# Two-sided edge scores as 32-row column tiles on the unmasked 160 columns, and a new order of steps

## The chip, the cores and the metric

One Trainium2 chip; the program runs on all 8 of its cores, each on its own eighth of the batch, with no exchange between them. The metric is the device time, in microseconds, of the slowest core. Lower is better.

## The reference, cut to what matters

64 graphs of 128 nodes with 384 features, 8 graphs per core. A two-layer graph network with masked two-sided scores, a residual and layer norm, then a 12-head attention with the adjacency as bias, and again residual and layer norm. What the change touches is `u`: of each pair of nodes only one of the two products is used, the left one on and above the diagonal, the right one below it.

```python
adj_tri = jnp.triu(adj, k=1)
diag_mask = jnp.triu(adj, k=0) - adj_tri
h = hidden_state
for l in range(2):
    m_left = jnp.einsum('bsh,oh->bso', h, W_left[l])
    m_right = jnp.einsum('bsh,oh->bso', h, W_right[l])
    u_left = jnp.einsum('bih,bjh->bij', h, m_left) / temper
    u_right = jnp.einsum('bih,bjh->bij', h, m_right) / temper
    u = u_left * adj_tri + u_left * diag_mask + u_right * jnp.swapaxes(adj_tri, 1, 2)
    delta_exp_u = jnp.exp(u) * adj
    attention = delta_exp_u / (jnp.sum(delta_exp_u, axis=2, keepdims=True) + 1e-10)
    ctx = jnp.matmul(attention, jnp.einsum('bsh,oh->bso', h, W_lin[l]) + b_lin[l])
    h = jax.nn.relu(_layer_norm(ctx, ln_a[l], ln_b[l]))
x = _layernorm(x + h)
x = _layernorm(x + multi_head_attention(x, adj))
```

## The kernel before

**Numbers.** Every f32 matrix product of weights or activations is made of f16 halves: an operand is split into a high half (ACT copies it to f16) and a low half (DVE or POOL subtracts), and a product takes three terms, high by high, high by low, low by high. With 384 features in three chunks of 128 that makes nine products per result. Products of probabilities, contexts and transposes stay f32.

**Steps.** Each core's 8 graphs go through a list of named steps; the sides `m`, and `qk`, are made for two graphs (a pair) at once. For layer 0: `load_xT`, `x_hi`, `x_lo`, then `m0_0`, `m0_1`, `m0_2` (one per output chunk, 18 products each of 128x256: three terms, three chunks, two sides), their copies `m_hi0_c` (ACT) and `m_lo0_c` (DVE), `lin0` (nine products of 384 columns), `u0` (the scores), `mask0` (DVE multiplies the scores by `side_mask`), `side0` (POOL adds the two sides), `exp0` (ACT), `att0` (POOL), `ctx0` (two f32 product records), its statistics (`bn_ctx0`, `aggr_ctx0`, `root_ctx0`, ...), `norm0`, `zT`, `relu`, `h_hi`, `h_lo`. Layer 1 repeats this with index 1. Then come `gain`, `sum`, `x1`, `xT`, `qk0` to `qk2`, `direct` (head scores, 36 products of 32 rows by 128 columns), `scores`, `probs`, `p_scale`, `pT`, `p_copy`, `v`, `oT` (12 heads, each a 128x32 stationary tile, that write four groups of 32 partitions), `y`, `add`, statistics, `result`, `store`.

**The scores before.** `sidesT` holds, per chunk, side, graph of the pair and node. `u_product` (from L536) makes nine products per graph and layer, each with 128 nodes of `actT` as stationary operand and 2 x 128 columns of `sidesT` moving (both sides, two runs), all 256 columns accumulated in one PSUM bank. `mask` reads 256 columns of that bank. There are 8 graphs x 2 layers = 16 such steps per core. Helper `split_product` (L457 is its matmul) serves nearly all f16 products, so its line stands for many steps; they are told apart by tile names.

**The order.** `TIMETABLE` is one list of `graph:step` entries. `run` gives each engine its own steps out of it, in that order; so does SP with its DMA issues. The list also fixes which of the 8 PSUM banks a step gets (`plan_banks`) and the count that each semaphore wait asks for (`Signal`). Nothing is reordered at run time except that an engine waits for its semaphores. Weights come in 14 parts (`load_w0` to `load_w13`), are scaled and split by `w_hi` (ACT, L655) and `w_lo` (DVE, L785): parts 0 and 1 are the two sides of `m0_0`, 2 is `m0_1`, 3 is `m0_2`, 4 is `lin0`, 5 to 7 are layer 1's sides, 8 is `lin1`, 9 to 11 are `qk`, 12 and 13 are `v` and `y`.

**Unused code.** `LATE = ()`: functions for "late" graphs (`o_third`, `late_y_product`, and others) are never called. Only `ident_scaled`, a constant that they would use, is still filled by POOL at the start.

Of the kernel before, what the change touches and what calls it, by code (L numbers as in the profile page):

```python
# [49 lines left out]
1:lin1 3:aggr_ctx0 0:w_lo6 0:h_lo 2:root_ctx0 0:m1_0 1:load_x 3:root_ctx0 3:spread0 0:m1_1 3:scale0 3:shift_ctx0  # L50
2:spread0 0:w_hi10 5:load_xT 2:scale0 2:shift_ctx0 1:lin_bias1 3:norm0 0:m_hi1_0 2:norm0 0:w_lo9 0:m1_2 0:m_hi1_1
4:load_xT 0:m_lo1_0 0:m_hi1_2 3:zT 0:w_lo10 0:lin1 0:m_lo1_1 3:relu 0:m_lo1_2 2:zT 3:h_hi 2:relu 1:u1 3:h_lo 2:h_hi 0:u1
1:mask1 2:h_lo 1:edge_bias 4:x_hi 0:lin_bias1 3:lin1 0:mask1 0:side1 0:w_hi12 0:exp1 2:m1_0 1:side1 1:exp1 0:att1 0:ctx1
0:bn_ctx1 0:w_hi13 2:m1_1 1:att1 0:aggr_ctx1 2:load_x 0:root_ctx1 0:w_lo11 0:spread1 2:m_hi1_0 1:ctx1 2:m1_2 4:load_adj
2:edge_bias 2:m_lo1_0 2:m_hi1_1 4:x_lo 5:x_hi 1:bn_ctx1 0:scale1 1:aggr_ctx1 3:load_x 0:shift_ctx1 4:masks 0:load_x
2:m_lo1_1 1:root_ctx1 1:spread1 2:m_hi1_2 1:scale1 1:shift_ctx1 3:lin_bias1 2:m_lo1_2 2:lin1 5:x_lo 2:u1 7:load_xT
5:load_adj 1:norm1 3:u1 6:load_xT 3:mask1 4:m0_0 4:m0_1 0:norm1 1:gain 7:x_hi 4:m0_2 1:sum 6:x_hi 2:lin_bias1 4:m_hi0_0
4:m_hi0_1 4:m_lo0_0 4:m_lo0_1 4:lin0 5:masks 2:mask1 1:bn_sum 4:m_hi0_2 0:gain 3:side1 1:aggr_sum 0:sum 4:m_lo0_2
1:var_sum 0:bn_sum 5:u0 0:aggr_sum 7:x_lo 3:exp1 6:x_lo 2:side1 1:root_sum 3:att1 4:u0 3:ctx1 5:mask0 0:var_sum 2:exp1
5:side0 2:att1 4:mask0 0:root_sum 5:lin0 1:x1 2:ctx1 4:side0 0:x1 0:xT 3:bn_ctx1 0:xT_hi 1:xT 3:aggr_ctx1 6:m0_0  # L60
4:lin_bias0 5:exp0 5:lin_bias0 5:att0 2:bn_ctx1 3:root_ctx1 4:exp0 2:aggr_ctx1 4:load_x 1:xT_hi 0:w_lo13 5:ctx0 1:xT_lo
3:spread1 6:m0_1 3:scale1 0:xT_lo 2:root_ctx1 6:load_adj 4:att0 4:ctx0 6:m_hi0_0 0:qk0 5:bn_ctx0 6:m_hi0_1 3:shift_ctx1
5:aggr_ctx0 3:norm1 4:bn_ctx0 2:spread1 4:aggr_ctx0 2:scale1 5:root_ctx0 4:root_ctx0 0:qk_hi0 0:qk1 0:w_lo12 5:spread0
4:spread0 5:scale0 0:qk_hi1 4:scale0 4:shift_ctx0 5:shift_ctx0 2:shift_ctx1 0:qk2 2:norm1 6:m0_2 6:m_lo0_0 3:gain
4:norm0 6:masks 0:qk_hi2 0:qk_lo0 4:zT 6:m_lo0_1 3:sum 7:load_adj 5:norm0 6:m_hi0_2 0:qk_lo1 3:bn_sum 7:masks 0:qk_lo2
5:zT 4:relu 1:direct 3:aggr_sum 5:relu 6:m_lo0_2 2:gain 1:scores0 5:h_hi 1:scores1 5:h_lo 1:scores2 7:u0 2:sum 7:lin0
3:var_sum 4:h_hi 6:u0 0:direct 2:bn_sum 6:mask0 1:min 1:live 1:probs0 2:aggr_sum 4:h_lo 2:var_sum 6:side0 7:mask0 4:m1_0
6:exp0 0:scores0 5:load_x 1:probs1 6:lin0 7:side0 7:lin_bias0 4:m_hi1_0 0:scores1 7:exp0 1:probs2 6:lin_bias0 4:m1_1
6:load_x 4:m1_2 2:root_sum 7:att0 6:att0 4:m_hi1_1 7:ctx0 0:scores2 0:probs0 3:root_sum 3:x1 4:m_lo1_0 2:x1 2:xT
# [1109 lines left out]
```

## Time and profile before

| what | value |
|---|---|
| median of 3 runs | 195.26 us (194.72 to 195.41) |
| the profiled execution, its own time | 193.51 us |
| its span on the slowest core (core 3), first to last instruction | 191.8 us |
| spans of the eight cores | 190.4 to 191.8 us |
| granted TensorE clock, mean of a core | 0.991 to 0.999 |
| busy: PE, PEld (weight loads), DVE, ACT, POOL | 94%, 73%, 77%, 63%, 56% of the span |
| share of the chain that ended last: PE, DVE, DMA, POOL | 64%, 10%, 7%, 6% |

Matmuls are pipelined: a 128x256 product is shown for 0.27 us, while the next one starts 0.11 us after it. So a share of busy time says little of PE; the distance between starts is its cost. Durations below come from the one profiled execution, on core 3. In a timeline row the first number is the start, the second the time from the first start to the last end of the instructions merged into the row, xN their number.

### The profile page before, as it was taken

How to read it: one execution, taken by the hardware profiler on the slowest of the kernel's cores; microseconds unless marked ns; L12 is line 12 of the kernel's file. 1: busy time of each engine (PE TensorE's matmuls, PEld its weight loads, DVE VectorE, ACT ScalarE, POOL GpSimd, SP SyncE). 2: the span in 40 equal slices, each digit the busy share in tenths (PEclk: the TensorE clock that was granted, in tenths of full speed). 3: DMA queues.
4: the chain of work that ended last, by engine and by line, in shares of the span. 5: the costliest groups of instructions: out<-in, count | busy, mean ns of one | idle time of the engine just before them, and what ended most of it. 6: DMA issues, size and time to landing. Idle time of an engine off the chain costs nothing.

```text
span 191.8 us, 5126 instructions; the slowest of 8 cores (190.4 to 191.8 us)
## 1 busy us (share of the span) xinstructions
...
## 2 busy tenths in 40 slices
...
GB/s 122 256 257 223 301 290 286 123 65 5 78 140 5 5 116 15 3 0 5 82 3 0 0 5 2 0 3 0 3 0 5 2 3 0 3 0 5 44 164 123
...
## 3 DMA queue, kind: packets, MB, share of 16 engines
...
## 4 chain that ended last, share of the span: by engine, by line
PE 64%; DVE 10%; DMA 7%; POOL 6%; SPq 4%; ACT 4%; issue 3%; POOLq 0%; DVEq 0%
PE psum L457 48%; DMA scores_or_probsT<-weights_dram 7%; PE psum L555 6%; PE psum L607 5%; PE psum L621 3%; DVE z L913 2%; POOL attT L1053 2%; SPq L409 2%; PE psum L465 2%; SPq L412 1%; DVE bn L919 1%; DVE scores_or_probsT L933 1%; ACT input_or_hT L708 1%; POOL z L1084 1%; SPq L396 1%
## 5 line engine op out<-in xcount | busy, mean ns | idle before, releaser
L457 PE MATMUL psum<-actT_hi,w_sides_hi 128*128 128x256 f16 x144 | 39.3, 273 | 1.6 <-POOL actT_lo L1036 0.9
L457 PE MATMUL psum<-actT_lo,w_sides_hi 128*128 128x256 f16 x144 | 39.2, 273 | 0.0
L457 PE MATMUL psum<-actT_hi,w_sides_lo 128*128 128x256 f16 x144 | 39.2, 273 | 0.0
L728 ACT ACTIVATE probs<-scores_or_probsT,minus_max 128x128 f32<-128x128 f32 x96 | 37.1, 390 | 1.0 <-DVE minus_max L933 1.0
L1098 POOL TENSOR_TENSOR probs<-probs,prob_scale 128x512 f32<-128x512 f32 x24 | 25.4, 1078 | 12.0 <-DVE prob_scale L966 11.8
L660 ACT ACTIVATE sidesT_hi<-psum 128x512 f16<-128x512 f32 x24 | 14.1, 591 | 17.1 <-PE psum L457 17.1
L933 DVE CUSTOM_DVE_ANT_0 scores_or_probsT<-psum,edge_bias 128x128 f32<-128x128 f32 x96 | 21.5, 285 | 1.1 <-PE psum L596 1.1
L457 PE MATMUL psum<-x1T_hi,w_sides_hi 128*128 128x256 f16 x72 | 19.6, 273 | 0.0
L457 PE MATMUL psum<-x1T_hi,w_sides_lo 128*128 128x256 f16 x72 | 19.6, 273 | 0.0
L457 PE MATMUL psum<-x1T_lo,w_sides_hi 128*128 128x256 f16 x72 | 19.6, 272 | 0.0
L801 DVE TENSOR_TENSOR sidesT_lo<-psum,sidesT_hi 128x512 f16<-128x512 f32 x24 | 16.2, 680 | 4.4 <-ACT sidesT_hi L660 4.4
L728 ACT ACTIVATION_READ_ACCUMULATOR probs<-scores_or_probsT,minus_max 128x1 f32 x96 | 18.2, 189 | 0.0
L1066 POOL TENSOR_TENSOR root<-moments,half_power 128x1 f32<-128x1 f32 x16 | 11.1, 701 | 12.0 <-DVE moments L861 12.0
L457 PEld LDWEIGHTS psum<-actT_hi,w_sides_hi 128*128 128x128 f16 x144 | 14.1, 98 | 4.8 <-issue 2.0
L1072 POOL TENSOR_TENSOR ln_scale<-moments,minus_half_power 128x1 f32<-128x1 f32 x16 | 9.1, 570 | 14.1 <-DVE moments L869 14.0
L660 ACT ACTIVATE scores_or_probsT<-psum 128x512 f32<-128x512 f32 x24 | 13.5, 593 | 5.2 <-PE psum L607 5.2
L457 PEld LDWEIGHTS psum<-actT_lo,w_sides_hi 128*128 128x128 f16 x144 | 14.1, 98 | 2.4 <-issue 0.7
L457 PE MATMUL psum<-w_full_hi,actT_hi 128*128 128x384 f16 x48 | 15.6, 326 | 0.0
L457 PE MATMUL psum<-w_full_lo,actT_hi 128*128 128x384 f16 x48 | 15.6, 326 | 0.0
L457 PE MATMUL psum<-w_full_hi,actT_lo 128*128 128x384 f16 x48 | 15.6, 326 | 0.0
L457 PEld LDWEIGHTS psum<-actT_hi,w_sides_lo 128*128 128x128 f16 x144 | 14.1, 98 | 1.7
L851 DVE BATCH_NORM_STATS2 bn<-psum 128x6 f32<-128x384 f32 x16 | 9.0, 561 | 6.8 <-PE psum L555 6.7
...
## 6 DMA issues: line engine op xcount, KB each, us to landing
probs<-weights_dram SPq DMA_DIRECT2D x7, 384.0 KB, 14.4
...
input_or_hT<-xT_dram SPq DMA_DIRECT2D x8, 192.0 KB, 4.5
x_nat<-x_dram SPq DMA_DIRECT2D x8, 192.0 KB, 3.7
...
out_dram<-x SPq DMA_DIRECT2D x4, 192.0 KB, 2.2
out_dram<-input_or_hT SPq DMA_DIRECT2D x4, 192.0 KB, 1.9
```

The lines of the kernel that those rows point to most:

```text
L457: last = pe.matmul(to, lhs(lh, t), rhs(rh, t), start=(t == 0 and k == 0), stop=(t == HC - 1 and k == 2))
L555: pe.matmul(bank(n, f"ctx{l}", 0, H + 1), attT[s][:, :], lin[s][:, :], start=True, stop=True).then_inc(filled.sem, 1)
L607: last = pe.transpose(bank(n, f"pT{k}", j * P, (j + 1) * P), probs[n % SETS][:, k * HB + j, :], ident[:, :])
L621: last = pe.matmul(to[g * D:(g + 1) * D, c * P:(c + 1) * P], v[s][:, h * D:(h + 1) * D], scores_or_probsT[s][:, h, :], start=True, stop=True)
L660: act.activation(to, source, ACT.Copy).then_inc(act_took.sem, 1)
L728: last = act.activation(probs[s][:, h, :], scores_or_probsT[s][:, h, :], ACT.Exp, bias=minus_max[s][:, h:h + 1], scale=-1.0, accum_out=row ...
L801: dve.tensor_tensor(lo, source, hi, ALU.subtract).then_inc(dve_took.sem, 1)
L851: dve.bn_stats(bn[FIRST][s][:, :], bank(n, f"ctx{l}", 0, H)).then_inc(own.sem, 1)
L933: last = dve.tensor_tensor_reduce(out=scores_or_probsT[s][:, h, :], in0=bank(n, use, k * P, (k + 1) * P), in1=edge_bias[s][:, :], scale=-S ...
L1066: pool.tensor_tensor(root[n % SETS][:, :], moments[FIRST][n % SETS][:, 1:2], half_power[:, :], ALU.pow)\
L1072: pool.tensor_tensor(ln_scale[k][n % SETS][:, :], moments[k][n % SETS][:, 1:2], minus_half_power[:, :], ALU.pow).then_inc(root_ready.sem, 1)
L1098: pool.tensor_tensor(probs[s][:, third_heads(k), :], probs[s][:, third_heads(k), :], prob_scale[s][:, third_heads(k)].unsqueeze(2).to_broa ...
```

## The change

Three things. The scores: of the nine products of a `u` step the first is made as before (all 128 stationary columns, 256 moving columns, it starts the accumulation), each of the other eight is split into four matmuls, one for each block of 32 rows of the result. The block at row r writes partitions r to r+31 and moves only columns r to r+159. For this the right side now stands first in memory, then the left: row p needs the right side's columns above p and the left side's up to p, so the block's needs are one run of 160. Products per step: 1 + 32 in place of 9, and as many weight loads. The layout: `sidesT` is chunk, graph, (right, left) in one run of 256; `m` writes its PSUM bank in that order, each side's two graphs 256 columns apart; `masks` fills `side_mask` in the new order. The order: `TIMETABLE` is a new list of the same steps, for all engines and for the loads. The unused code is gone, with it `ident_scaled`.

```diff
 TIMETABLE = """
-0:load_w0 1:load_xT 1:x_hi 0:load_xT 0:w_hi0 0:load_w1 0:x_hi 3:load_xT 1:first_x_lo 2:load_xT 0:load_w2 0:load_w3
-0:load_w4 3:load_adj 0:w_lo0 0:first_x_lo 0:w_hi1 0:w_lo1 3:x_hi 0:m0_0 2:x_hi 3:x_lo 0:w_hi2 2:load_adj 0:w_lo2
-0:load_adj 0:m_hi0_0 0:w_hi3 0:w_lo3 1:load_adj 2:x_lo 2:m0_0 2:m0_1 1:masks 0:load_lin0_rows 0:m0_1 0:load_w8 0:w_hi4
-0:m_hi0_1 0:load_w6 0:w_lo4 0:m_lo0_0 0:m_lo0_1 2:m_hi0_0 0:m0_2 0:m_hi0_2 0:m_lo0_2 2:m_lo0_0 0:w_hi8 0:edge_bias
-1:lin0 1:u0 2:m_hi0_1 2:m0_2 0:load_w7 1:mask0 0:masks 0:load_w5 0:u0 3:masks 1:side0 1:exp0 0:w_lo8 1:lin_bias0
-2:m_hi0_2 1:att0 1:ctx0 2:m_lo0_1 0:mask0 1:bn_ctx0 1:aggr_ctx0 2:m_lo0_2 0:side0 2:masks 3:edge_bias 0:exp0 1:root_ctx0
...
+1:load_xT 1:x_hi 0:load_w0 0:load_xT 0:load_w1 0:w_hi0 0:x_hi 0:w_lo0 0:load_w2 1:first_x_lo 2:load_xT 0:w_hi1 3:load_xT
+0:load_w3 0:w_hi2 0:first_x_lo 2:x_hi 3:x_hi 0:load_w7 0:w_hi3 0:w_lo1 0:m0_0 2:x_lo 0:w_lo2 0:m_hi0_0 3:x_lo 0:load_w4
+0:m0_1 0:w_lo3 2:m0_0 3:load_adj 1:load_adj 0:load_w6 2:m_hi0_0 0:m_lo0_0 0:m0_2 2:m0_1 0:m_hi0_1 0:m_hi0_2 0:w_hi4
+0:m_lo0_1 0:m_lo0_2 2:m_lo0_0 1:masks 0:load_adj 2:m_hi0_1 3:masks 0:u0 1:u0 0:load_w5 0:masks 0:w_lo4 2:m0_2 2:m_lo0_1
+1:mask0 1:side0 1:lin0 0:lin0 0:load_lin0_rows 1:exp0 2:m_hi0_2 0:mask0 2:load_adj 0:load_w8 1:att0 2:m_lo0_2
+1:lin_bias0 0:side0 0:lin_bias0 2:masks 0:exp0 0:att0 1:ctx0 0:ctx0 0:w_hi6 1:bn_ctx0 1:aggr_ctx0 0:bn_ctx0 0:load_rows
...
-LATE = ()
+BLOCK = 32
...
-        sidesT = [pair_sets(f"sidesT_{h}", [P, HC, 2, PAIR, P], F16) for h in ("hi", "lo")]
+        sidesT = [pair_sets(f"sidesT_{h}", [P, HC, PAIR, 2 * P], F16) for h in ("hi", "lo")]
...
             def m(n, l, c):
                 act_split(l, *both(n))
-                both_sides(n, f"m{l}_{c}", l, c, actT)
+                to = bank(n, f"m{l}_{c}").rearrange("p (g s n) -> p s g n", g=PAIR, s=2)
+                both_sides(n, f"m{l}_{c}", l, c, actT, (to[:, 1], to[:, 0]))
...
             def u_product(n, l):
 
                 bank_free(n, f"u{l}")
-                to = bank(n, f"u{l}", 0, 2 * P).rearrange("p (s n) -> p s n", s=2)
                 for c in range(HC):
 
                     pe.wait_ge(act_took.sem, act_took.at(first(n), f"m{l}_{c}"))
                     pe.wait_ge(dve_took.sem, dve_took.at(first(n), f"m{l}_{c}"))
-                    last = split_product(to, halves_of(actT, n),
-                                         lambda h, t: sidesT[h][pair_set(n)][:, t, :, n % PAIR, :], (c,))
+                    for k, (hh, sh) in enumerate(((HI, HI), (HI, LO), (LO, HI))):
+                        h, sides = actT[hh][pair_set(n)][:, c, n % PAIR, :], sidesT[sh][pair_set(n)][:, c, n % PAIR, :]
+                        if c == 0 and k == 0:
+                            pe.matmul(bank(n, f"u{l}", 0, 2 * P), h, sides, start=True, stop=False)
+                            continue
+
+
+                        for r in range(0, P, BLOCK):
+                            used = slice(r, r + P + BLOCK)
+                            last = pe.matmul(bank(n, f"u{l}")[r:r + BLOCK, used], h[:, r:r + BLOCK], sides[:, used],
+                                             start=False, stop=(c == HC - 1 and k == 2))
                 last.then_inc(filled.sem, 1)
...
-                pool.tensor_tensor(side_mask[s][:, 0, :], adj_T[s], tri_left[:, :], ALU.mult)
-                pool.tensor_tensor(side_mask[s][:, 1, :], adj_nat[s], tri_right[:, :], ALU.mult)\
+                pool.tensor_tensor(side_mask[s][:, 1, :], adj_T[s], tri_left[:, :], ALU.mult)
+                pool.tensor_tensor(side_mask[s][:, 0, :], adj_nat[s], tri_right[:, :], ALU.mult)\
                     .then_inc(masks_ready.sem, 1)
...
-            pool.memset(ident_scaled[:, :], 0.0)
...
-            pool.affine_select(out=ident_scaled[:, :], in_=ident_scaled[:, :], compare_op=ALU.not_equal, fill=W_SCALE,
-                               base=0, pattern=[[-1, P]], channel_multiplier=1).then_inc(ident_scaled_ready, 1)
```

## Rows read from the trace of the kernel before

**Rows 1.** Busy time of each engine in three stretches of core 3.

```profile
core 3: us, PE busy (x) PEld busy (x) DVE busy (x) ACT busy (x) POOL busy (x), PEclk, DMA share, GB/s
36.00:105.00 69.00, 68.69 (x613) 55.02 (x612) 51.34 (x173) 40.22 (x113) 39.25 (x58) 1.00 0.16 41
105.00:128.00 23.00, 22.07 (x240) 17.42 (x238) 20.15 (x78) 15.16 (x47) 16.26 (x20) 1.00 0.01 2
128.00:180.00 52.00, 51.59 (x635) 38.80 (x634) 49.06 (x201) 43.96 (x164) 34.32 (x40) 1.00 0.02 6
```

**Rows 2.** Groups of instructions by line: busy us, mean ns, idle before.

```profile
L457 PE MATMUL psum<-sidesT_hi,actT_hi 128*128 128x256 f16 x48 | 13.1, 273 | 0.9 <-DVE sidesT_lo L801 0.9
...
L621 PE MATMUL psum<-scores_or_probsT,v 128*32 128x128 f32 x192 | 6.9, 277 | 0.0
```

**Rows 3.** Timeline of PE: first and last product of a `u0`, then an `m0`.

```profile
20.44 0.27 PE L457 MATMUL psum<-sidesT_hi,actT_hi 128*128 128x256 f16 x1
...
21.31 0.27 PE L457 MATMUL psum<-sidesT_hi,actT_lo 128*128 128x256 f16 x1
21.42 0.27 PE L457 MATMUL psum<-actT_hi,w_sides_hi 128*128 128x256 f16 x1
```

**Rows 4.** Timeline of PE around an `oT` step: the last `ctx1` record, `oT`, `pT`.

```profile
133.67 0.49 PE L555 MATMUL psum<-lin,attT 128*128 128x385 f32 x1
134.09 0.86 PE L621 MATMUL psum<-scores_or_probsT,v 128*32 128x128 f32 x24
134.88 0.66 PE L607 MATMUL psum<-ident,probs 128*128 128x128 f32 x4
```

**Rows 5.** The same `oT` to 134.12, to 134.26; its weight loads to 134.14.

```profile
134.09 0.32 PE L621 MATMUL psum<-scores_or_probsT,v 128*32 128x128 f32 x4
...
134.09 0.42 PE L621 MATMUL psum<-scores_or_probsT,v 128*32 128x128 f32 x8
...
134.09 0.16 PEld L621 LDWEIGHTS psum<-scores_or_probsT,v 128*32 128x32 f32 x8 [0.55 <-issue]
```

**Rows 6.** Timeline of PE: a `direct` step and the `u0` behind it.

```profile
86.07 0.68 PE L596 MATMUL psum<-qkT 32*128 32x128 f16 x36
86.68 0.28 PE L457 MATMUL psum<-sidesT_hi,actT_hi 128*128 128x256 f16 x1
86.80 0.27 PE L457 MATMUL psum<-sidesT_lo,actT_hi 128*128 128x256 f16 x1
```

**Rows 7.** Timeline of the start: waits of PE, and of ACT and DVE for weights.

```profile
7.68 0.52 ACT L655 ACTIVATE w_sides_hi<-probs 128x384 f16<-128x384 f32 x1 [0.80 <-DMA probs<-weights_dram]
...
9.73 0.27 PE L457 MATMUL psum<-actT_hi,w_sides_lo 128*128 128x256 f16 x1
10.93 0.27 PE L457 MATMUL psum<-actT_hi,w_sides_hi 128*128 128x256 f16 x1 [0.93 <-POOL actT_lo L1036]
...
11.10 0.84 ACT L655 ACTIVATE w_sides_hi<-probs 128x768 f16<-128x768 f32 x1 [1.72 <-DMA probs<-weights_dram]
...
11.98 0.96 DVE L785 SCALAR_TENSOR_TENSOR w_sides_lo<-probs,w_sides_hi 128x768 f16<-128x768 f32 x1 [3.18 <-ACT w_sides_hi L655]
...
22.23 1.16 ACT L655 ACTIVATE w_full_hi<-scores_or_probsT 128x1152 f16<-128x1152 f32 x1 [2.46 <-DMA scores_or_probsT<-weights_dram]
...
24.26 0.27 PE L457 MATMUL psum<-sidesT_hi,actT_lo 128*128 128x256 f16 x1
25.35 0.89 PE L555 MATMUL psum<-lin,attT 128*128 128x385 f32 x2 [0.82 <-POOL attT L1053]
```

**Rows 8.** DMA issues by line: KB each, median us from issue to landing.

```profile
probs<-weights_dram SPq DMA_DIRECT2D x7, 384.0 KB, 14.4
...
input_or_hT<-xT_dram SPq DMA_DIRECT2D x8, 192.0 KB, 4.5
...
probs<-weights_dram SPq DMA_DIRECT2D x2, 192.0 KB, 4.0
```

**Rows 9.** Timeline of PE: products of graph 7's `u1` that waited.

```profile
125.68 0.27 PE L457 MATMUL psum<-sidesT_hi,actT_hi 128*128 128x256 f16 x1 [0.72 <-DVE sidesT_lo L801]
...
126.36 0.27 PE L457 MATMUL psum<-sidesT_hi,actT_hi 128*128 128x256 f16 x1 [0.19 <-DVE sidesT_lo L801]
```

**Rows 10.** Timeline of POOL: the removed constant's second instruction.

```profile
2.31 0.29 POOL L1117 TENSOR_SCALAR_AFFINE_SELECT ident_scaled<-ident_scaled 128x128 f32<-128x128 f32 x1
```

More of the change, by code:

```diff
@@ L50 @@
[L50 to L69, printed above, removed]
@@ new lines @@
+1:side1 2:m1_0 0:exp1 1:exp1 0:att1 0:w_hi11 1:edge_bias 0:load_w9 1:att1 1:ctx1 5:x_hi 2:m_hi1_0 7:load_xT 0:ctx1
+0:w_hi10 1:bn_ctx1 1:aggr_ctx1 1:root_ctx1 2:m_lo1_0 0:bn_ctx1 3:lin_bias1 1:spread1 2:m1_1 5:x_lo 2:m1_2 0:aggr_ctx1
+4:x_hi 1:scale1 4:load_adj 1:shift_ctx1 2:m_hi1_1 1:norm1 4:x_lo 2:m_lo1_1 0:root_ctx1 2:m_hi1_2 2:m_lo1_2 1:load_x
+4:m0_0 0:spread1 4:m_hi0_0 0:w_lo10 0:w_hi9 2:edge_bias 1:gain 2:u1 3:u1 1:sum 2:mask1 1:bn_sum 0:scale1 1:aggr_sum
+2:side1 6:load_xT 1:var_sum 5:load_adj 4:m_lo0_0 3:mask1 2:lin1 7:x_hi 4:m0_1 3:side1 5:masks 2:exp1 0:shift_ctx1 5:lin0
@@ new lines @@
+0:norm1 1:root_sum 0:w_lo11 6:x_hi 2:lin_bias1 4:m_hi0_1 2:att1 0:gain 2:ctx1 4:m0_2 4:m_lo0_1 3:exp1 4:m_hi0_2
+3:edge_bias 4:lin0 2:bn_ctx1 5:lin_bias0 0:sum 4:m_lo0_2 3:att1 4:u0 2:aggr_ctx1 1:x1 4:masks 7:x_lo 2:root_ctx1
+3:load_x 4:mask0 5:u0 5:mask0 0:bn_sum 2:spread1 6:x_lo 4:side0 4:lin_bias0 0:aggr_sum 7:load_adj 1:xT 4:exp0 2:scale1
+3:ctx1 5:side0 5:exp0 5:att0 4:att0 2:shift_ctx1 4:load_x 3:bn_ctx1 6:m0_0 0:var_sum 4:ctx0 5:ctx0 0:w_lo9 2:norm1
+3:aggr_ctx1 0:root_sum 4:bn_ctx0 6:m0_1 1:xT_hi 3:root_ctx1 5:bn_ctx0 3:spread1 6:m_hi0_0 0:x1 3:scale1 4:aggr_ctx0
@@ new lines @@
+1:xT_lo 5:aggr_ctx0 0:xT 0:xT_hi 6:m_hi0_1 0:xT_lo 2:load_x 2:gain 4:root_ctx0 2:sum 0:w_lo13 2:bn_sum 6:load_adj
+5:root_ctx0 6:m0_2 6:m_hi0_2 5:spread0 3:shift_ctx1 4:spread0 0:qk0 5:scale0 5:shift_ctx0 4:scale0 4:shift_ctx0 0:qk1
+3:norm1 5:norm0 6:m_lo0_0 6:m_lo0_1 7:masks 4:norm0 6:masks 5:zT 0:qk_hi0 6:m_lo0_2 0:qk2 3:gain 0:qk_hi1 0:qk_lo0
+5:relu 6:u0 0:qk_lo1 3:sum 3:bn_sum 7:u0 0:qk_hi2 0:qk_lo2 2:aggr_sum 6:mask0 7:mask0 2:var_sum 2:root_sum 6:side0
+7:side0 4:zT 5:h_hi 1:direct 4:relu 1:scores0 4:h_hi 3:aggr_sum 3:var_sum 1:scores1 1:probs0 4:h_lo 6:lin0 1:scores2
```

195 lines of the change are left out of this document (72 added, 123 removed).

## The prediction

> **What bounds the kernel now.** I read the table of stretches first, then the groups by line, then the timeline of PE product by product. The table says that from 36 to 180 us PE is shown busy for all but some 1.7 us of 144 [rows 1]. A busy matmul row is not cost in itself, so I went to the starts: in a score step the first and the ninth product start 20.44 and 21.31, eight distances of 0.109 us, and the next step's first product follows at the same distance [rows 3]. PE streams without a gap; the kernel is bound by the sum of such distances, plus what PE waits at the start and late. DVE is the second limit: 69.2 of the 75 us from 105 to 180 are busy [rows 1]. A PE that gets faster there meets a DVE that has 8% left. At the start PE waits for loads and what hangs on them [rows 7].
>
> **The scores, step by step.** A step costs nine distances now, 9 x 0.109 = 0.983 us. After, it is one such product and eight rounds of four. Before has no f16 round of 32-column tiles; the nearest is `oT`, tiles of the same shape in f32. There four products start within 0.03 us (0.32 us long in all, 0.27 to 0.30 each), and eight have started by 134.24 (134.09 + 0.42 - 0.27), so the second four began about 134.22 [rows 5]. The four do run side by side. Six rounds: 0.86 - 0.28 = 0.59 us from first to last start, less 0.02 spread in the last four and 0.13 for the first round, leaves 0.44 for four rounds, 0.109 each [rows 2, 4]. What sets that 0.109? For 128 columns of f32 it is 0.85 ns a column, twice the f16 product's 0.109/256 = 0.43. So it looks like streaming, and 160 columns of f16 would take 0.068 to 0.069. `direct` supports it: nine rounds of four f16 products of 128 columns take 86.68 - 86.07 = 0.61 with 0.09 for leaving, 0.058 each [rows 6]; that is 36 products and 36 loads, so issuing eight instructions in 0.058 us is possible, and 0.069 asks for less. I take R = 0.069. The bounds are 0.058 (fewer columns, the other tile shape) and 0.109 (same shape, f32).
>
> **Entering and leaving the tiles.** `oT` starts at 134.09. The product ahead of it started at 133.67 and streams 385 f32 columns, 385 x 0.85 ns = 0.327, to 134.00: 0.094 is lost [rows 4]. Its first round took 0.13 and not 0.109: 0.024 more. The last four start by 134.68, stream to 134.79, and the next product starts at 134.88: 0.094 lost again [rows 4]. The product behind a change of shape also takes 0.012 more to its successor (86.68 to 86.80) [rows 6]. The new step mixes shapes, so each of the 16 pays all this. On such changes the Trainium skill has a rule against this edit: in TensorEngine Tiling (Array Packing), Tiling Modes, Key Properties, it says that changing the tiling mode drains the engine. The trace agrees, with 0.094 us each way; without a drain the saving would be 16 x 0.19 = 3 us larger.
>
> The step after: 0.109 + 0.094 + 0.024 + 0.020 (spread) + 8R + 0.094 + 0.012 = 0.353 + 8R = 0.905 us with R = 0.069. That is 0.078 less, 16 x 0.078 = **1.25 us** saved. At R = 0.058 it is 2.7 us saved, at R = 0.109 it is 0.242 more a step, 3.9 us lost. Break-even is R = 0.079.
>
> **The layout.** ACT, DVE and the masks handle the same elements. The score step read its sides as two runs before and still kept 0.109 [rows 3], so runs on the reading side are free. `m` now writes two runs 256 columns apart; no row shows such a write. Free is the lower bound; the upper is two products of 128 columns, 2 x 0.058 = 0.116 in place of 0.109, 0.007 x 432 products (8 graphs in pairs, 6 steps, 18 each) = 3.0 us. I take nothing, as the whole product stays one instruction, and keep the other end.
>
> **The removed constant** frees POOL of 0.29 us ending at 2.60, and of a memset ahead of it [rows 10]. POOL's next work is `x_lo`, which waits for loads of x; PE took its result at 10.93 [rows 7]. So nothing is gained; without that cover it would be those tenths of a microsecond.
>
> **The new order at the start.** PE's second `m` step used to be graph 2's, which waited for x: 9.73 + 0.11 to 10.93, 1.09 us [rows 7]. Now it is `m0_1` of graph 0, which needs weight part 2, and the loads of graphs 2 and 3 stand behind that part. 768 KB had been issued up to part 1, which ACT took at 7.68, and 1536 KB up to part 2, taken at 11.10: 225 KB per us [rows 7, 8]. With 384 KB less ahead of it, part 2 lands at about 9.4; `w_hi` 0.84, `w_lo` 0.96 [rows 7], so `m0_1` starts near 11.25, a wait of 1.4: 0.3 worse. Queued behind `w_hi2` on ACT are now both `x_hi` of graphs 2 and 3, and `x_lo` on POOL behind those; PE reaches them only after `m0_1`, 18 x 0.109 = 2 us later, so they stay covered. The wait at 24.26 + 0.11 to 25.35, 0.98 us, came from ACT, which stood 2.46 us in `w_hi8` until part 8 landed at 22.23, with `exp0` and through it `att0` and `ctx0` behind [rows 7]. In the new list `u0` of both graphs comes earlier, two `exp0` stand ahead of `w_hi8`, and both `lin0` lie between `u0` and `ctx0`. This wait should go. Start: +0.3 - 0.98 = **-0.7 us**; bounds 0 and -1.0. Part 7 now stands ahead of part 4 and pushes `lin0` back 384/225 = 1.7 us, but `lin0` itself stands two score steps and an `m` step later.
>
> **The rest of the order.** The last steps (`oT` and `y` of graphs 5 and 7) are as before. In the late half DVE's steps are shuffled but not fewer, so part of what PE gains comes back there as waits like those of 0.72 and 0.19 before graph 7's `u1` [rows 9]. Up to all of 1.95 could come back; the free 8% of DVE says not all. I take 0.45.
>
> **Sum.** -1.25 - 0.7 + 0.45 = -1.5 us on an execution of 193.51 (span 191.8 and 1.7 around it). The median of the runs is 195.26, 0.9% above the profiled one; the difference carries over: **193.8 us**. A measurement tells about 0.5% (1.0 us) from no change.
>
> **Rivals.** (a) *Hidden*: PE's gain turns into waits for DVE late in the kernel, and the order brings none: 195.3, within 0.5%. For it: DVE's 92%. Against: by the order, all but the `u1` of graphs 6 and 7 come before 105 us, where PE alone is full. 0.26. (b) *The tile's weight loads set the round*, on the other side: each round needs four loads, and if these cannot hide, R is that of `oT`, 0.109. The step costs 1.225, the sum is +3.9 - 0.7 = +3.2: 198.4. It decides from R = 0.079 on. Against it: eight loads of `oT` were under way within 0.16 us of its start [rows 5], which is not one behind the other, and the four products of its first round are all stretched by the same 0.03. For it: 0.109 is no proof of streaming, as f32 loads may take as long. 0.10. The Trainium skill would lean to (b): TensorEngine Tiling, Restrictions and Gotchas, says that column tiling excludes the fast weight load, and TensorE: Matmul & The Clock Gate, LDWEIGHTS, puts a load at columns/1.2 ns; worked out as an estimate, four loads of 32 in turn are 107 ns, and the step 1.21 us. No row here shows an f16 load of that shape. (c) *A new wait* of some 3 us from the order, or `m`'s split writes at their upper bound: 193.8 + 3.0 = 196.8. 0.06. (d) *More*: no give-back, and the waits before graph 7's `u1` (0.91) go too: 195.26 - 1.95 - 0.9 = 192.4. 0.10. That the four blocks run one after another (R = 0.28, 27 us slower) is excluded by rows 5.
>
> **How the numbers follow.** The forecast, a saving between 1.0 and 2.5, has 0.48. Faster: 0.48 + 0.10 = 0.58. Same: 0.26. Slower: 0.16. The range goes from below (d) to the upper part of (c): 191.8 to 196.8 leaves out (b) and a little below.
>
> **What would show it.** Rounds of four starting every 0.069 in the score steps, a step of 0.90, 0.09 lost before and after the tiles; a second `m` step starting near 11.25 and no gap ahead of the first `ctx0`; the same distance of 0.109 in `m`; DVE's busy time unchanged. I am wrong if rounds are near 0.1, if `m`'s products stand 0.116 apart, or if PE shows new waits that sum to more than 2 us after 100 us.

## The result and the profile after

The changed kernel takes 194.49 us (median of 15 runs) against 195.01 us for the kernel before on the same chip: ratio 0.9974 with a 95% interval of 0.9963 to 0.9985. That is 0.5 us faster, where 1.5 were forecast, and within the 0.5% that I had called no change. The runs below are of five batches (numbered in the text), each with the kernel before in it; in the second and the fourth the cores of one die had a lower granted clock in nearly every run, the kernel before's too, so there only medians of one batch are compared, without an interval.

The scores came out as forecast. First the timeline of PE after, two score steps of layer 0 at full clock between `lin0` and `m1_0` (start, length, engine, line, operation).

```profile
46.15 0.33 PE L438 MATMUL psum<-w_full_hi,actT_lo 128*128 128x384 f16 x1
46.31 0.27 PE L499 MATMUL psum<-sidesT_hi,actT_hi 128*128 128x256 f16 x1
46.52 0.25 PE L505 MATMUL psum<-sidesT_lo,actT_hi 128*32 128x160 f16 x4
46.59 0.24 PE L505 MATMUL psum<-sidesT_hi,actT_lo 128*32 128x160 f16 x4
...
47.01 0.24 PE L505 MATMUL psum<-sidesT_hi,actT_lo 128*32 128x160 f16 x4
47.19 0.28 PE L499 MATMUL psum<-sidesT_hi,actT_hi 128*128 128x256 f16 x1
...
47.89 0.24 PE L505 MATMUL psum<-sidesT_hi,actT_lo 128*32 128x160 f16 x4
48.07 0.34 PE L438 MATMUL psum<-w_full_hi,actT_hi 128*128 128x384 f16 x1
...
49.54 0.27 PE L438 MATMUL psum<-actT_hi,w_sides_hi 128*128 128x256 f16 x1
49.65 0.27 PE L438 MATMUL psum<-actT_lo,w_sides_hi 128*128 128x256 f16 x1
```

From one whole product to the next step's is 47.19 - 46.31 = 0.88 us, against 0.98 before [rows 3]. Seven distances between rounds take 47.01 - 46.52 = 0.49, 0.07 each. The products of `m` still stand 0.11 apart.

What the order did shows in the table of stretches (busy us of each engine, then the granted clock PEclk), here of the slowest core after, which answers [rows 1].

```profile
core 2: us, PE busy (x) PEld busy (x) DVE busy (x) ACT busy (x) POOL busy (x), PEclk, DMA share, GB/s
...
15.40:32.00 16.60, 16.60 (x213) 11.32 (x211) 9.59 (x25) 7.75 (x13) 8.02 (x16) 0.84 0.66 224
...
36.00:105.00 69.00, 68.27 (x854) 52.56 (x855) 51.48 (x171) 40.05 (x103) 38.46 (x56) 1.00 0.25 61
105.00:128.00 23.00, 22.28 (x277) 17.35 (x279) 19.49 (x87) 18.01 (x65) 17.32 (x22) 1.00 0.01 3
128.00:180.00 52.00, 50.31 (x634) 38.10 (x623) 48.55 (x194) 42.99 (x161) 33.91 (x40) 1.00 0.02 6
```

PE stood idle for 1.7 us from 36 to 180 before [rows 1]; it now stands idle for 0.73 + 0.72 + 1.69 = 3.1. The view of PE's waits says for what (line waiting, engine waited for, us in total, times, longest).

```profile
engine line waited for: us in total, times, longest us
PE psum L558 <- DVE minus_max L882: 2.7, 4, 0.9
...
PE psum L438 <- DVE w_sides_lo L735: 1.3, 1, 1.3
```

L558 is the `direct` step, L882 is DVE's reading of scores out of PSUM. Before, no `direct` step is in that view as waiting for DVE. A `direct` fills four of the eight banks, and the plan that the order fixes gives graph 4's `direct` three of the banks of graph 5's, and graph 0's `direct` two of graph 1's. PE gets there before DVE has read them, as a timeline of both engines at graph 4's step shows (first row: graph 5's `direct`).

```profile
144.26 0.68 PE L558 MATMUL psum<-qkT 32*128 32x128 f16 x36 [0.26 <-issue]
...
148.89 0.28 DVE L882 CUSTOM_DVE_ANT_0 scores_or_probsT<-psum,edge_bias 128x128 f32<-128x128 f32 x1
149.54 0.68 PE L558 MATMUL psum<-qkT 32*128 32x128 f16 x36 [0.88 <-DVE minus_max L882]
150.47 0.29 DVE L882 CUSTOM_DVE_ANT_0 scores_or_probsT<-psum,edge_bias 128x128 f32<-128x128 f32 x1 [0.36 <-PE psum L558]
```

The row of DVE at 148.89 is the last read of graph 5's scores. The sharing of banks is not new: in the order of before graph 4's `direct` has three banks of graph 5's too, and graph 0's three of graph 1's. What is new is the time between. The same three rows before:

```profile
143.80 0.68 PE L596 MATMUL psum<-qkT 32*128 32x128 f16 x36
...
147.64 0.29 DVE L933 CUSTOM_DVE_ANT_0 scores_or_probsT<-psum,edge_bias 128x128 f32<-128x128 f32 x1
...
148.89 0.68 PE L596 MATMUL psum<-qkT 32*128 32x128 f16 x36
```

Before, DVE's last read starts 3.84 us after graph 5's `direct` and PE is back after 5.09; in the new order the read starts after 4.63, as other steps stand between DVE's reads, and PE is there after 4.40 (149.54 less its wait of 0.88, less 144.26).

The start answers [rows 7]: the second `m` step starts at 11.36 (11.25 forecast) after a wait of 1.25, and the first `ctx0` follows `lin0` with no wait shown.

```profile
11.36 0.27 PE L438 MATMUL psum<-actT_hi,w_sides_hi 128*128 128x256 f16 x1 [1.25 <-DVE w_sides_lo L735]
...
27.21 0.37 PE L438 MATMUL psum<-w_full_hi,actT_lo 128*128 128x384 f16 x1
27.41 1.99 PE L516 MATMUL psum<-lin,attT 128*128 128x385 f32 x4
```

So the rows that I had named as signs of being right came out, and the time did not. Of the signs of being wrong, the new waits after 100 us just came: 0.61, 0.88 and 0.55 us before the `direct` of graphs 3, 4 and 7, 2.04 where I had set 2. The theory to test: the tiles are worth what I forecast, and the new order costs time, at its start and by its `direct` steps. The rival: the tiles' gain is hidden behind DVE and the order costs nothing.

### The profile page after: what moved, and what is told of

Read it like the earlier page. It is cut to its first block, busy times and chain, and to the rows that moved or that the text cites. A ratio compares the mean times of both kernels' runs of the same rounds, so it can differ in the third digit from the quotient of the medians.

```text
span 192.5 us, 5896 instructions; the slowest of 8 cores (191.0 to 192.5 us)
## 1 busy us (share of the span) xinstructions
PE 179.9 (93%) x2144; PEld 136.2 (71%) x2144; DVE 146.3 (76%) x512; ACT 121.3 (63%) x363; POOL 107.9 (56%) x154
## 4 chain that ended last, share of the span: by engine, by line
PE 77%; DVE 13%; DMA 3%; issue 2%; SPq 1%; ACT 0%; POOLq 0%; POOL 0%; DVEq 0%
PE psum L438 52%; PE psum L516 6%; PE psum L505 6%; PE psum L569 5%; DVE scores_or_probsT L882 5%; DMA probs<-weights_dram 3%; PE psum L446 3%; PE psum L558 3%; PE psum L583 2%; PE psum L499 1%; DVE z L862 1%; DVE input_or_hT L847 1%; DVE qkT L751 1%; DVE minus_min L892 1%; DVE minus_max L882 1%
## 5 line engine op out<-in xcount | busy, mean ns | idle before, releaser
L882 DVE CUSTOM_DVE_ANT_0 scores_or_probsT<-psum,edge_bias 128x128 f32<-128x128 f32 x96 | 21.8, 283 | 3.7 <-PE psum L558 3.7
L1001 POOL TENSOR_TENSOR root<-moments,half_power 128x1 f32<-128x1 f32 x16 | 9.7, 605 | 17.5 <-DVE moments L811 17.2
L657 ACT ACTIVATE z<-psum,ln_shift,ln_scale 128x384 f32<-128x384 f32 x16 | 10.5, 670 | 11.8 <-DVE ln_shift L839 11.7
L438 PE MATMUL psum<-w_full_hi,actT_hi 128*128 128x384 f16 x48 | 16.1, 335 | 0.0
L438 PE MATMUL psum<-w_full_lo,actT_hi 128*128 128x384 f16 x48 | 16.1, 334 | 0.0
```

The costliest lines, as they stand in the source:

```text
L438: last = pe.matmul(to, lhs(lh, t), rhs(rh, t), start=(t == 0 and k == 0), stop=(t == HC - 1 and k == 2))
L657: act.activation(z[s][:, :], bank(n, f"ctx{l}", 0, H), ACT.Identity, bias=ln_shift[s][:, :], scale=ln_scale[FIRST][s][:, :]).then_inc(act_ ...
L882: last = dve.tensor_tensor_reduce(out=scores_or_probsT[s][:, h, :], in0=bank(n, use, k * P, (k + 1) * P), in1=edge_bias[s][:, :], scale=-S ...
L1001: pool.tensor_tensor(root[n % SETS][:, :], moments[FIRST][n % SETS][:, 1:2], half_power[:, :], ALU.pow)\
```

## The experiments

**The two halves, each alone.** The new kernel with the old list, and the old kernel with the new list; the same edit with the sides changed.

```diff
 TIMETABLE = """
-1:load_xT 1:x_hi 0:load_w0 0:load_xT 0:load_w1 0:w_hi0 0:x_hi 0:w_lo0 0:load_w2 1:first_x_lo 2:load_xT 0:w_hi1 3:load_xT
+0:load_w0 1:load_xT 1:x_hi 0:load_xT 0:w_hi0 0:load_w1 0:x_hi 3:load_xT 1:first_x_lo 2:load_xT 0:load_w2 0:load_w3
...
```

> The tiled scores and the new layout, with the order of before. Theory A: the changed kernel lost its gain to a stretch at a granted clock of 0.81 from about 16 to 31 us, and that stretch comes from the new order, as it begins before the first tile. Then this kernel shows a mean clock of 0.99 or more on every core, no stretch at 0.81, score steps of about 0.88 us in place of 0.98 and a time of about 195.0 - 1.6 = 193.4 us (ratio 0.990 to 0.994). Theory B: the tiles draw the stretch on themselves. Then it shows here too, the mean clock is 0.98, and the time is 194 to 196. Theory C: the gain is lost to waits for DVE late in the kernel. Then the clock is 1.0 and the time still within 0.3% of before.

> The scores and the layout of before, with the new order. Theory A: the stretch at 0.81 is here as well, 6 to 15 us long, mean clock about 0.98; no gain from tiles, so the time is that of the changed kernel plus 1.6, about 196.1 us (ratio 1.004 to 1.008). Theory B: clock 0.99 or more, no stretch, and a time of 194.0 to 195.0. Theory C: like before or up to 1 us slower, at full clock.

Measured on one chip, in the first batch (before 193.98): tiles in the old order 193.0, ratio 0.996 (0.9941 to 0.9978); old scores in the new order 194.72, ratio 1.0044 (1.0029 to 1.006). The order by itself costs about 0.85 us. Both profiles have a mean clock of 0.99 or more on every core and no stretch at 0.81, so the tiles do not bring that stretch, nor does the order. With the old scores the `direct` steps wait just as long, so their wait is not the tiles' gain that meets DVE:

```profile
PE psum L596 <- DVE minus_max L933: 2.7, 4, 0.9
PE psum L457 <- DVE w_sides_lo L785: 2.6, 2, 1.5
```

**Both again, side by side on another chip (third batch).**

> The changed kernel once more, beside the three that follow. If its gain is 0.5 us as first measured, its ratio to the kernel before is 0.997; the earlier chip gave 0.995.

> The tiles and the new layout in the order of the kernel before, on the same chip as the changed kernel. Theory (the order gives back part of what the tiles gain): 0.5 to 1.2 us below the changed kernel, ratio to before 0.992 to 0.996. Rival (the order costs nothing, the tiles are simply worth 0.5 us in time): equal to the changed kernel within 0.3 us.

The changed kernel 0.9976 (0.9964 to 0.9988), tiles in the old order 0.9933 (0.9918 to 0.9948), 0.4% apart: the tiles give 1.3 us, and the order takes 0.8 back. To see where, I summed PE's waits over the eight cores: the distance between the first products of successive steps, less that distance where nothing waits. Means of a core, in us:

| stretch | first chip: old order | first chip: new order | second chip: old order | second chip: new order |
|---|---|---|---|---|
| 10 to 60 | 2.5 | 2.9 | 3.4 | 4.0 |
| 60 to 105 | 1.0 | 1.0 | 1.1 | 1.2 |
| 105 to 150 | 2.4 | 2.9 | 2.4 | 2.8 |
| 150 to 190 | 1.6 | 1.5 | 1.6 | 1.6 |

(First chip: tiles in the old order, old scores in the new. Second chip: tiles in both; its first row holds a lower clock in both columns.) A change of tile shape, 0.09 us, counts as a wait in this table, in both orders alike. By it the new order loses 0.4 and 0.6 us at the start and 0.5 and 0.4 from 105 to 150. There the waits of 1.3 us inside graph 7's `u1` are gone, as my rival (d) had it for 0.91, and 0.7 and 0.95 us before the `direct` of graphs 3 and 4 have come.

A second measure does without a distance where nothing waits: PE's time between the same two steps in both orders, mean of the cores. Steps that only one order has in between are taken off at their cost (a score step 0.88 us, or 0.98 with the old scores; an `xT` 0.33). From the first product to graph 1's `direct` the new order loses 0.1 us on the first chip and 0.3 on the second; the two dies of the first chip differ there by more, -0.2 and 0.5. From graph 1's `direct` to graph 4's it loses 0.9 and 1.0, and 0.85 to 0.99 on each die. Behind that it gains 0.2 on both. So most of what the order costs lies in the stretch in which its `direct` steps wait; what it loses in its first 60 us is given back in part before the first of them.

Two single cores show the late part: PE's busy time in the last stretch, first of tiles in the old order, then of old scores in the new one.

```profile
core 0: us, PE busy (x) PEld busy (x) DVE busy (x) ACT busy (x) POOL busy (x), PEclk, DMA share, GB/s
...
128.00:180.00 52.00, 51.57 (x634) 38.62 (x632) 49.04 (x200) 43.75 (x164) 34.41 (x39) 1.00 0.02 6
```

```profile
core 1: us, PE busy (x) PEld busy (x) DVE busy (x) ACT busy (x) POOL busy (x), PEclk, DMA share, GB/s
...
128.00:180.00 52.00, 50.31 (x612) 38.15 (x610) 48.28 (x194) 42.78 (x162) 33.67 (x40) 1.00 0.02 6
```

**The loads.** The new list with the old sequence on SP's queue, and the old list with the new one, each in the same slots.

```diff
-1:load_xT 1:x_hi 0:load_w0 0:load_xT 0:load_w1 0:w_hi0 0:x_hi 0:w_lo0 0:load_w2 1:first_x_lo 2:load_xT 0:w_hi1 3:load_xT
+0:load_w0 1:x_hi 1:load_xT 0:load_xT 0:load_w1 0:w_hi0 0:x_hi 0:w_lo0 3:load_xT 1:first_x_lo 2:load_xT 0:w_hi1 0:load_w2
...
```

> The changed kernel with the loads alone issued in the sequence of before; every engine's own order is the new one. If the sequence of the loads (weight parts 2, 3, 7 and 4 ahead of the adjacency) brings the low clock, because of what the DMA moves while PE starts, the stretch at 0.81 is gone, and the time is 192 to 194.5 although the second m step, which needs part 2, starts up to 1.5 us later. If the order of PE's own steps brings it, the stretch stays, the mean clock is 0.98 and the time is 194.5 to 196.5.

> The kernel of before with the loads alone in the new sequence. If the loads bring the low clock, there is a stretch at 0.81 between 15 and 33 us, mean clock 0.98, and the time rises by 1.5 to 3 us to 196.5 to 198. If the order of the steps on the engines brings it, the clock stays at 0.99 or more and the time stays within 1 us of before, 194.5 to 196 (graphs 2 and 3 arrive later, and lin0's weights by 1.7 us).

Ratios 1.011 (1.0088 to 1.0132) and, from two executions alone, 1.061 (1.0576 to 1.0644). Loads and steps belong together: with the graphs' loads ahead of part 2, the second `m` step waits 3.1 us for `w_sides_lo` (first row); with part 2 ahead and the old steps, it waits 3.3 for `x_lo`, and a `zT` later 4.9 (the other two).

```profile
PE psum L438 <- DVE w_sides_lo L735: 3.1, 1, 3.1
```

```profile
PE psum L465 <- ACT z L700: 4.9, 1, 4.9
PE psum L457 <- POOL actT_lo L1036: 3.3, 1, 3.3
```

Part of both losses is the clock. Behind that wait (3.1 us on core 0) PE was granted 0.50, the lower of the clock's two levels, for 3.4 us on six of the eight cores; the other run shows 0.50 on every core. Here core 0 of the first run, in the wait and after it:

```profile
core 0: us, PE busy (x) PEld busy (x) DVE busy (x) ACT busy (x) POOL busy (x), PEclk, DMA share, GB/s
10.00:13.00 3.00, 0.06 (x1) 0.00 (x0) 0.95 (x1) 1.82 (x4) 0.41 (x1) 1.00 1.00 334
14.40:17.70 3.30, 3.30 (x18) 2.36 (x16) 0.80 (x2) 0.00 (x0) 2.14 (x4) 0.50 1.01 258
```

Neither run shows the stretch at 0.81. So of the two sequences the new one is the better for the new list; this does not tell what the start of the changed kernel lost.

**The order split at 35 us.** Tiles throughout; the first 149 steps of the old list and then the new one, and the reverse.

```diff
-1:load_xT 1:x_hi 0:load_w0 0:load_xT 0:load_w1 0:w_hi0 0:x_hi 0:w_lo0 0:load_w2 1:first_x_lo 2:load_xT 0:w_hi1 3:load_xT
+0:load_w0 1:load_xT 1:x_hi 0:load_xT 0:w_hi0 0:load_w1 0:x_hi 3:load_xT 1:first_x_lo 2:load_xT 0:load_w2 0:load_w3
...
```

> The changed kernel with the first 149 steps of the order taken from the kernel before (up to graph 1's second lin_bias, about 35 us; loads included) and the rest in the new order. In the profiles the waits of PE from 10 to 60 us sum to 1.9 us (before) to 2.6 us (tiles in the old order, same chip) against 2.9 to 3.9 in the new order. Theory (the new start is itself slower, against my forecast of 0.7 us gained): 0.3 to 0.7 us below the changed kernel, ratio to before 0.994 to 0.996. Rival (all that the order loses is lost later, and the start gains as forecast): 0.5 us or more above the changed kernel, ratio 1.000 or more.

> The counterpart: the first 146 steps in the new order, the rest in the order of before. Theory (about half of the order's 0.75 us lies in the start, half in the direct steps of the rest): between the two, 0.2 to 0.6 us below the changed kernel, ratio 0.994 to 0.997. If the start alone costs all of it: equal to the changed kernel, 0.9976. If the rest alone does: equal to the tiles in the old order, 0.993.

Medians of the fourth batch: before 200.43, old start 198.04, new start 203.85. The old start with the new rest is 1.2% under the kernel before, but only 1.0 us on cores 0 to 3, whose clock was the kernel before's (0.981); the changed kernel, 0.4 to 0.8 us under by die in the third batch, did not run beside it, so neither theory nor rival is shown. The reverse says nothing of the start: the seam itself made new waits, 1.9 us of a `zT` and 2.1 us of score steps, and behind them the clock was at 0.50 for 3.4 us or more on five of the eight cores.

```profile
PE psum L505 <- DVE sidesT_lo L751: 2.1, 4, 0.9
PE psum L446 <- ACT z L657: 1.9, 1, 1.9
```

**The `direct` steps later.** First three of them, each one or a few steps further back on PE; then two; then three with an edit on DVE (its diff is against the run with three).

```diff
-7:lin0 1:min 5:h_lo 1:probs1 0:direct 2:x1 3:root_sum 6:exp0 4:m1_0 7:exp0 5:load_x 6:lin_bias0 1:probs2 4:m_hi1_0
+7:lin0 1:min 5:h_lo 1:probs1 4:m1_0 2:x1 3:root_sum 6:exp0 0:direct 7:exp0 5:load_x 6:lin_bias0 1:probs2 4:m_hi1_0
...
-2:probs0 6:m1_2 1:residual 5:aggr_sum 6:m_lo1_0 6:m_hi1_1 1:p_scale1 2:probs1 5:var_sum 1:p_scale2 5:root_sum 7:lin1
+2:probs0 3:direct 1:residual 5:aggr_sum 6:m_lo1_0 6:m_hi1_1 1:p_scale1 2:probs1 5:var_sum 1:p_scale2 5:root_sum 7:lin1
...
```

> The changed kernel, but PE reaches the direct steps of graphs 0, 3 and 4 one step later: behind graph 4's m1_0, graph 6's m1_2 and graph 4's v. Theory (these steps wait for banks that VectorE still reads as the scores of graphs 1, 2 and 5, and the order reaches them too early): of the 2.7 us that PE stands before the three, at least 1.5 go, and the time falls by 0.5 to 1.5 us. Rival (VectorE is what is late, and whatever PE does ahead of it is waited for later): the same 2.7 us turn up before other steps, the time stays within 0.3 us of the changed kernel.

Ratio 1.0008 (0.9997 to 1.002): the time got worse by 0.6 us against the changed kernel beside it. The three waits went (2.7 to 0.3 us, mean of the cores; the 0.3 is three changes of shape), and PE reached graph 4's `qk0` 1.1 us earlier after its first product. It lost that behind graph 4's `direct`:

```profile
152.00 0.29 DVE L882 CUSTOM_DVE_ANT_0 scores_or_probsT<-psum,edge_bias 128x128 f32<-128x128 f32 x1 [2.18 <-PE psum L558]
...
152.85 0.55 DVE L751 TENSOR_TENSOR oT_lo<-psum,oT_hi 128x384 f16<-128x384 f32 x1
...
153.55 0.32 PE L438 MATMUL psum<-w_full_hi,oT_hi 128*128 128x384 f16 x1 [1.82 <-DVE oT_lo L751]
```

DVE, which does its steps in the list's order, stood 2.18 us at graph 4's scores; the low half of graph 0's `o` is behind them, and PE's `y` waits for it.

> The changed kernel with only the direct steps of graphs 0 and 3 one step later on PE (behind graph 4's m1_0 and graph 6's m1_2). In the run that also moved graph 4's direct, PE reached graph 4's qk0 1.1 us earlier after its first product than in the changed kernel; what it lost came after that, when graph 0's y waited 1.8 us for a result that stands behind graph 4's scores in VectorE's queue. Theory (a direct step reached before VectorE has read the banks is lost time of PE): 0.6 to 1.1 us below the changed kernel, ratio 0.992 to 0.995. Rival (VectorE is the bound from there on and takes it back): within 0.3 us of the changed kernel, 0.996 to 0.999.

> The changed kernel with the direct steps of graphs 0 and 3 one step later, on another chip. On the chip of its first run, where one die was slow throughout, the other die's cores were 1.4 us under the kernel before, against 0.4 to 0.7 for the changed kernel elsewhere. Theory: ratio to before 0.992 to 0.995. Rival (no effect): 0.9975.

The two moves alone: in the fourth batch 198.96 against 200.43, cores 0 to 3 1.4 us under the kernel before; in the fifth 0.9964 (0.9938 to 0.9989), 0.7 us. The waits went (the view below shows two left, 1.4 us, of the four with 2.7), but the interval holds both the theory's 0.995 and the rival's 0.9975. That PE gains 1.1 us by 134 us is shown, by the run with three moves; that it is worth that in time is not.

```profile
PE psum L558 <- DVE minus_max L882: 1.4, 2, 0.9
```

```diff
-2:pT2 5:probs1 3:p_scale0 7:xT_hi 4:scores0 0:o_lo 4:v 4:scores1 4:probs0 7:xT_lo 4:direct 4:v_bias 4:probs1 4:scores2
+2:pT2 5:probs1 3:p_scale0 7:xT_hi 0:o_lo 4:scores0 4:v 4:scores1 4:probs0 7:xT_lo 4:direct 4:v_bias 4:probs1 4:scores2
```

> The run with three direct steps later, with one edit more: on VectorE the low half of graph 0's o stands ahead of graph 4's scores instead of behind the first of them. There PE's 0:y waited 1.9 us (mean over the cores) for that low half while VectorE itself stood waiting for graph 4's direct step. Theory (the loss of that run was this queue alone): the 1.9 us fall to 0.2 or less, and the time comes to 0.8 to 1.8 us below that run, ratio to before 0.992 to 0.997. Rival (VectorE was idle too long anyway, the loss only moves to a later step): within 0.4 us of it, 0.999 to 1.003.

0.9996 (0.9966 to 1.0027), no better than the 1.0008 without the edit on another chip, and 0.3% over the two moves in the same batch, where the two intervals overlap. The wait before `y` went; the next one came, 1.3 us for DVE's low half of x1, while DVE again had stood 1.72 us waiting for the scores. The rival fits, though the theory's upper end, 0.997, is just inside the interval.

```profile
151.04 0.29 DVE L882 CUSTOM_DVE_ANT_0 scores_or_probsT<-psum,edge_bias 128x128 f32<-128x128 f32 x1 [1.72 <-PE psum L558]
...
153.65 0.27 PE L438 MATMUL psum<-x1T_hi,w_sides_hi 128*128 128x256 f16 x1 [1.31 <-DVE x1T_lo L751]
```

So the three waits are not of one kind. Before graph 4's `direct` PE's wait of 0.9 us kept DVE's own at 0.36; a later `direct` trades it for some 2 us of DVE, which is busy for 48.6 of the 52 us there.

**More of the same tiles.** All nine products tiled (columns that the masks drop then keep what the bank held), in the new and the old order, and the two whole products of a pair side by side. All three ran beside the changed kernel (second batch).

```diff
-                        if c == 0 and k == 0:
+                        if c == 0 and k == 0 and n < PAIR and l == 0:
...
-                                              start=False, stop=(c == HC - 1 and k == 2))
+                                              start=(c == 0 and k == 0 and not (n < PAIR and l == 0)),
+                                              stop=(c == HC - 1 and k == 2))
```

```diff
+                for g in pair:
+                    h, sides = operands(g, 0, 0)
+                    pe.matmul(bank(g, f"u{l}", 0, 2 * P), h, sides, start=True, stop=False)
...
```

> The changed kernel once more, beside before, since neither the tiles with the old order nor the new order with the old scores showed the stretch at 0.81. Theory A: the stretch needs both together and belongs to this kernel; it is here again from about 16 us on, mean clock near 0.98 on a die, ratio 0.996 to 0.999. Theory B: it belongs to the chip on which the changed kernel was first run; here the clock is 0.99 or more, and the ratio is that of the new order alone (1.0044) less the tiles' 1.6 us, about 0.994 to 0.997. If it is B and the ratio is still about 0.996, the low clock does not explain the missing microsecond: the new order does.

> The changed kernel with all nine products of a score step as tiles, except in the first pair of layer 0, so that the two steps of a pair run with no change of shape between them (columns that the masks drop keep what the bank held). If the change of shape costs 0.094 us each way as predicted, a pair falls from 1.766 us to 0.094 + 0.010 + 18 x 0.069 + 0.020 + 0.094 + 0.012 = 1.47, seven pairs give 2.0 us, and the time is 1 to 2 us under the changed kernel. If the drain is not lost in truth, but hidden in the weight loads, only 7 x 0.08 = 0.6 us.

> The changed kernel with the two score steps of a pair made together: both whole products first, then all tiles of one graph, then of the other. The same products as in the changed kernel, and one change of shape less each way per pair. By the price of 0.094 and 0.104 us plus the slow first product a pair falls from 1.766 to about 1.55 us, 8 x 0.21 = 1.7 us less PE time; the time falls by 0.8 to 1.7 us. If the changes of shape cost nothing, the time stays.

> The tiles for all nine products with the order of before. With that order the eight tiled products gave a ratio of 0.996. Six of eight pairs stand side by side in it: 6 x 0.29 + 0.1 = 1.8 us less PE time. If the waits of the old order stay as they are, the ratio is 0.985 to 0.990; if they grow by what PE gains, 0.995.

Medians: before 198.13, changed 197.19, nine tiled 195.66, pair side by side 196.26, nine tiled in the old order 194.93. 195.66 less 194.93 is 0.7 us for the order, as in the other batches, but the clocks of the two differed (0.994 and 0.981 on cores 4 to 7), so this alone does not show it.

> The order of before with all nine products of a score step as four tiles of 160 columns, so that a step changes shape once on each side still but has no whole product (the columns that the masks drop keep what the bank held; the first steps of the first pair keep their whole product). From the round of 0.069: a step is 9 x 0.069 + 0.010 + 0.094 + 0.094 less the whole product's own 0.109, about 0.04 below the changed kernel's, and a pair of steps that follow one another no longer changes shape between them, 0.3 less a pair. Eight pairs: 14 steps by 0.04 and 6 to 7 pairs by 0.2 to 0.3, 1.5 to 2.5 us less on PE than tiles with one whole product. Theory (PE is the bound): 1.0 to 2.0 us below the run of tiles in the old order, ratio to before 0.983 to 0.989. Rival (PE's gain is hidden behind VectorE): within 0.5 us of it.

On the chip of the third batch: 191.64 us, ratio 0.983 (0.9817 to 0.9843), 3.3 us under the kernel before and 2.0 under tiles in the old order. The timeline shows a pair of steps as 18 rounds in one piece (first); with the pair side by side 16 rounds in one piece behind two whole products (second).

```profile
45.02 0.49 PE L446 MATMUL psum<-ident,z 128*128 128x128 f32 x3
45.45 0.25 PE L505 MATMUL psum<-sidesT_hi,actT_hi 128*32 128x160 f16 x4
...
46.63 0.24 PE L505 MATMUL psum<-sidesT_hi,actT_lo 128*32 128x160 f16 x4
46.81 0.34 PE L438 MATMUL psum<-w_full_hi,actT_hi 128*128 128x384 f16 x1
```

```profile
47.56 0.38 PE L507 MATMUL psum<-sidesT_hi,actT_hi 128*128 128x256 f16 x2
47.87 0.25 PE L516 MATMUL psum<-sidesT_lo,actT_hi 128*32 128x160 f16 x4
...
49.09 0.34 PE L438 MATMUL psum<-w_full_hi,actT_hi 128*128 128x384 f16 x1
```

A pair takes 46.81 - 45.45 + 0.09 of entry = 1.45 us, side by side 49.09 - 47.56 = 1.53, in the changed kernel 48.07 - 46.31 = 1.76, and 1.97 before. That the gain of 0.3 us a pair arrives whole in the time (7 pairs: 2.2 us of PE, 2.0 us of time) is against the rival that PE's gain is hidden behind DVE.

> The fastest so far (old order, all nine products of a score step tiled; columns that the masks drop keep what the bank held) with the u1 steps of graphs 7 and 6 moved behind graph 0's v on PE; there 6's u1 waits 1.27 us. If that wait is a bank that is read a little later, 0.5 to 1.0 us under the run without the move, ratio to before 0.978 to 0.981. If VectorE or ScalarE then get the masks late and PE's later steps wait instead: no change, 0.983.

```diff
-0:residual 1:p_scale2 7:u1 2:probs2 3:scores0 1:v_bias 6:u1 5:var_sum 4:root_sum 2:inverse 5:root_sum 4:edge_bias 0:pT0
-7:mask1 0:p_copy0 7:side1 0:v 6:mask1 3:scores1 7:lin1 4:x1 2:prob_scale 5:x1 7:exp1 3:probs0 5:xT 4:xT 6:side1 0:v_bias
+0:residual 1:p_scale2 0:pT0 2:probs2 3:scores0 1:v_bias 0:v 5:var_sum 4:root_sum 2:inverse 5:root_sum 4:edge_bias 7:u1
...
```

In the fourth batch 196.40 against 200.43, 2.0% less, and cores 0 to 3 3.0 us less; the unmoved order gave 1.7% and 3.3 us on another chip. No gain is shown: the wait went (it lay inside graph 7's `u1`, ahead of 6's), and 0.8 us before graph 5's `xT` and 0.6 before 0's `v` came (means of the cores).

## Why the prediction was wrong, by its own steps

- **The scores step** was right. R is 0.069 to 0.070 as taken; entering and leaving cost 0.099 and 0.096, close to the 0.094 taken; the first round is 0.010 longer and not 0.024, and the spread of the last is 0.010 and not 0.020. The step is 0.878 on average, not 0.905: 16 x 0.105 = 1.7 us of PE against 1.25 forecast, and 0.8 and 1.3 us of time in the two runs of the tiles alone.
- **Rival (b)** is out: the round takes 69 ns with its four loads. The estimate beside it, worked out from what the Trainium skill gives for one load (TensorE: Matmul & The Clock Gate, LDWEIGHTS), was 107 ns for four loads of 32 columns in turn. The trace does not agree: the four loads of a round start within 11 ns of one another (weight loads at 46.60 us, 0.11 for all four). A slip without weight: blocks one after another (R = 0.28) would cost 16 x 1.61 = 25.8 us by the same sum, not 27.
- **The layout** cost nothing: `m`'s products stand 0.109 apart with two runs written.
- **"The new order at the start: +0.3 - 0.98 = -0.7 us" is the step that failed.** Measured as PE's waits from 10 to 60 us it is +0.4 and +0.6, 1.1 to 1.3 us off; up to graph 1's `direct`, some of it given back, +0.1 and +0.3, still 0.8 to 1.0 off. The +0.3 held in part (before the second `m` step 1.1 us became 1.4 on one chip, 1.5 became 1.7 on the other). The -0.98 was a wait of core 3, whose trace I had read [rows 7]: over the eight cores PE waits 0.35 us before that `ctx0`. And waits came for which the sum had no term: 0.2 to 0.4 us each before graph 0's `ctx0` and `m1_0`. The time is that of the slowest core in each run, so a wait that one core has in one execution is not a term.
- **"The rest of the order", +0.45 given back late,** was somewhat too small (0.4 to 0.5 us by the waits from 105 to 150; 0.9 to 1.0 between the two `direct` steps, less 0.2 behind them) and had the wrong cause. I expected the tiles' gain to meet DVE. With the tiles alone nothing is given back there (2.4 us of waits against 2.3 before); with the old scores in the new order the same waits come. They are waits of `direct` steps for banks. My test, over 2 us of new waits after 100 us, caught them at 2.04 but was no measure of the loss, since waits of before, 0.91 us and more, went at the same time.
- **Sum.** By the times of the third batch -1.3 for the tiles and +0.8 for the order: -0.5, as measured. The order's +0.8 stands where I had -0.7 + 0.45 = -0.25. Rival (a) gave nearly this time, by luck: the gain was not hidden behind DVE, the order spent it.

What stays open: how much of the 0.8 us each `direct` step costs in time, since moving them did not give it back, and the start's share in time by itself, since the split runs had no changed kernel beside them.
